# Adder layers: one tile per tap, cut to the rows and columns inside the image, with the tap sums of y spread by DMA

### What is the reference?

```python
def adder_conv(x, w):
    """AdderNet 3x3 conv, stride 1, pad 1: out = -sum |patch - weight| (L1 distance)."""
    ...
    def per_channel(wc):
        return -jnp.sum(jnp.abs(p - wc[None, :, None]), axis=1)
    out = lax.map(per_channel, wf)
...
out = adder_conv(shift_conv(x, w_shift1, stride=1), w_add1)
out = jax.nn.relu(batchnorm(out, bn1_gamma, bn1_beta))
out = adder_conv(shift_conv(out, w_shift2, stride=1), w_add2)
out = batchnorm(out, bn2_gamma, bn2_beta)
return jax.nn.relu(out + residual)
```

### What does the change do?

A step takes 4 channels of every group, and every tap is a tile of its own: 36 per channel in nine quads, 14 by ScalarE and 22 by VectorE, which no longer adds tiles up. A tile holds only the rows and columns for which its tap reads inside the image, and y has no padding. The four tiles of a quad have the same shape. What the pixels outside the image contribute, and the `- y - w` part, come from 18 rows (`planes`): nine with ones on each tap's outside pixels, nine with the channel sum of y as each tap sees it. TensorE makes that sum in 7 matmuls for the next chunk, ScalarE copies it to SBUF, nine DMAs spread it, and the matmuls that open the sums of a chunk multiply the 18 rows by weights made once per layer. The next convolution comes in 7 pieces, copied by ScalarE instead of VectorE. GpSimd's sums and the matmuls that closed a chunk are gone, and the second layer's normalise is one ScalarE instruction.

```diff
-JS = 2
+JS = 4
 STEPS = PER_GROUP // JS
-ACT_TAPS = 4
 ACT_SLOTS, DVE_SLOTS = 5, 6
-TILES = (
-    "021000110101300",
-    "003011020010110",
-    "210100102000021",
-    "000212001021001",
+CHANNEL = (
+    ((N, N, N, N), "vavv"),
+    ((MID, MID, MID, MID), "avav"),
+    ((NW, NW, NE, NW), "vvav"),
+    ((WEST, WEST, WEST, WEST), "vava"),
+    ((NE, NE, NW, NE), "avvv"),
+    ((EAST, EAST, EAST, EAST), "vava"),
+    ((SW, SE, SW, SW), "avva"),
+    ((S, S, S, S), "vvav"),
+    ((SE, SW, SE, SE), "avva"),
 )
...
+def rows_within(tap):
+    dy = tap // 3 - 1
+    return (IMGS if dy < 0 else 0), (ROWS - IMGS if dy > 0 else ROWS)
+def cols_within(tap):
+    dx = tap % 3 - 1
+    return (1 if dx < 0 else 0), (W - 1 if dx > 0 else W)
...
+    for p in range(JS):
+        first.append(len(quads))
+        for taps, makers in CHANNEL:
+            q, quad = len(quads), []
+            for g, (tap, maker) in enumerate(zip(taps, makers)):
+                tiles = act if maker == "a" else dve
+                quad.append((len(tiles), maker, p, tap))
+                tiles.append((q, p, g, tap))
+            quads.append(quad)
+        last.append(len(quads) - 1)
...
-        y = [sb(f"y{i}", [C, HP * IMGS, WP]) for i in range(2)]
-        xin = sb("xin", [C, HP * IMGS, WP])
-        box = sb("box", [C, PIX])
...
+        def window(buf, tap):
+            (r0, r1), (c0, c1) = rows_within(tap), cols_within(tap)
+            up, left = (tap // 3 - 1) * IMGS, tap % 3 - 1
+            return buf[:, r0 + up:r1 + up, c0 + left:c1 + left]
+        def tile_of(ring, slot, tap):
+            (r0, r1), (c0, c1) = rows_within(tap), cols_within(tap)
+            return ring[:, slot, 0:(r1 - r0) * (c1 - c0)].rearrange("p (r w) -> p r w", w=c1 - c0)
+        def bank_rows(tap, b):
+            r0, r1 = rows_within(tap)
+            return max(r0, b * BANK_ROWS), min(r1, (b + 1) * BANK_ROWS)
+        def bank_out(g, tap, b):
+            (r0, r1), (c0, c1) = bank_rows(tap, b), cols_within(tap)
+            return rows_of(dist[PER_GROUP * g:PER_GROUP * (g + 1), b, :])[:, r0 - b * BANK_ROWS:r1 - b * BANK_ROWS, c0:c1]
+        def bank_in(tile, tap, b):
+            (r0, r1), (first, _) = bank_rows(tap, b), rows_within(tap)
+            return tile[:, r0 - first:r1 - first, :]
...
+            def spread_sums(c):
+                sp.wait_ge(sum_kept, BANKS * (c + 1))
+                for tap in range(TAPS):
+                    (r0, r1), (c0, c1) = rows_within(tap), cols_within(tap)
+                    sp.dma_start(plane(TAPS + tap)[:, r0:r1, c0:c1], window(plane(SUM_ROW), tap)).then_inc(planes_in, 16)
...
-                src = window(y[parity], ACT_TAPS)
-                for n in range(BOX_STEPS):
-                    if n:
-                        pool.wait_ge(boxed, c * BOX_STEPS + n)
-                        src = rows_of(box[:, :])
-                    pool.tensor_tensor(rows_of(box[:, :]), src, window(y[parity], ACT_TAPS + 1 + n), ALU.add)\
-                        .then_inc(boxed, 1)
...
-                    tap = taps[0]
-                    ins = dve.tensor_scalar(tile, window(y[parity], tap), w_now[:, p, g, tap:tap + 1], None, ALU.max)
-                    for tap in taps[1:]:
-                        ins.then_inc(dve_base, 1)
-                        sums += 1
-                        dve.wait_ge(dve_base, u * DVE_SUMS + sums)
-                        ins = dve.scalar_tensor_tensor(tile, window(y[parity], tap), w_now[:, p, g, tap:tap + 1], tile,
-                                                       ALU.max, ALU.add)
-                    ins.then_inc(dve_tiles, 1)
-                if more:
-                    dve.wait_ge(piece_done, BANKS + u + 1)
-                    dve.tensor_copy(y[1 - parity][:, bass.ds(jj * PIECE_ROWS + IMGS, PIECE_ROWS), 1:1 + W],
-                                    rows_of(piece_ps)).then_inc(piece_kept, 1)
+                    dve.tensor_scalar(tile_of(dve_ring, DVE_SLOT[t], tap), window(y[parity], tap), w_now[:, p, g, tap:tap + 1],
+                                      None, ALU.max).then_inc(dve_tiles, 1)
...
-                    dve.wait_ge(sums_done, c * BANKS + b + 1)
-                    dve.tensor_scalar(box[:, b * BANK_PIX:(b + 1) * BANK_PIX], dist[:, b, :], wsum[:, 0:1], None, ALU.add)\
-                        .then_inc(dve_kept, 1)
+                    dve.tensor_copy(out_now[:, b * BANK_PIX:(b + 1) * BANK_PIX], dist[:, b, :]).then_inc(dve_kept, 1)
...
+            def keep_piece(c, parity, jj):
+                act.wait_ge(piece_done, (c + 1) * BANKS + jj)
+                act.activation(y[1 - parity][:, bass.ds((jj - 1) * BANK_ROWS, BANK_ROWS), :], rows_of(piece_ps), ACT.Copy)\
+                    .then_inc(piece_kept, 1)
+            def keep_sum(c, jj):
+                act.wait_ge(sum_done, (c + 1) * BANKS + jj)
+                act.activation(planes[SUM_ROW:SUM_ROW + 1, bass.ds((jj - 1) * BANK_PIX, BANK_PIX)], sum_ps[0:1, :], ACT.Copy)\
+                    .then_inc(sum_kept, 1)
...
-                    act.activation(rows_of(act_ring[:, ACT_SLOT[t], :]), window(y[parity], tap), ACT.Abs,
+                    act.activation(tile_of(act_ring, ACT_SLOT[t], tap), window(y[parity], tap), ACT.Abs,
...
+            def next_sum(c, parity, jj):
+                pe.wait_ge(piece_kept, BANKS * (c + 1) + jj)
+                pe.matmul(rows_of(sum_ps), ones[:, :], y[1 - parity][:, bass.ds((jj - 1) * BANK_ROWS, BANK_ROWS), :],
+                          start=True, stop=True).then_inc(sum_done, 1)
...
-                        for g, (t, is_act, p) in enumerate(quad):
-                            tile = act_ring[:, ACT_SLOT[t], :] if is_act else dve_ring[:, DVE_SLOT[t], :]
-                            last = pe.matmul(dist[PER_GROUP * g:PER_GROUP * (g + 1), b, :],
-                                             pick[:, p, 0 if is_act else 1, :],
-                                             tile[:, b * BANK_PIX:(b + 1) * BANK_PIX], start=False, stop=False,
-                                             skip_group_check=True)
+                        for g, (t, maker, p, tap) in enumerate(quad):
+                            tile = tile_of(act_ring, ACT_SLOT[t], tap) if maker == "a" else tile_of(dve_ring, DVE_SLOT[t], tap)
+                            last = pe.matmul(bank_out(g, tap, b), pick[:, p, 0 if maker == "a" else 1, :],
+                                             bank_in(tile, tap, b), start=False, stop=False, skip_group_check=True)
...
-                    pe.matmul(dist[:, b, 0:1], zeros[:, :], ones[0:1, 0:1], start=True, stop=False,
-                              skip_group_check=True)
+                    pe.matmul(dist[:, b, :], planes_w[:, :], planes[0:2 * TAPS, b * BANK_PIX:(b + 1) * BANK_PIX],
+                              start=True, stop=False, skip_group_check=True)
...
-            def close_sums(c):
-                pe.wait_ge(boxed, c * BOX_STEPS + BOX_STEPS)
-                for b in range(BANKS):
-                    pe.matmul(dist[:, b, :], ones[:, :], box[:, b * BANK_PIX:(b + 1) * BANK_PIX], start=False,
-                              stop=True, skip_group_check=True).then_inc(sums_done, 1)
```

More of the change, by code:

```diff
@@ L13 @@
 H = W = 28
-HP, WP = H + 2, W + 2
+HP = H + 2
 TAPS = 9
@@ L52, in plan @@
+BY_MAX = tuple(tuple(sorted(taps[g] for taps, makers in CHANNEL if makers[g] == "v")) for g in range(GROUPS))
+PIECE_AT, SUM_AT = 20, 45
+SUM_QUAD = 18
+SUM_ROW = 32
+def rows_within(tap):
[4 more added lines that the diff above has]
+    return (1 if dx < 0 else 0), (W - 1 if dx > 0 else W)
 def plan():
-    taps_done = [0] * GROUPS
-    kind_done = [[0, 0] for _ in range(GROUPS)]
     quads, act, dve = [], [], []
-    first, last = [len(TILES[0])] * JS, [0] * JS
@@ L59, in plan @@
-    for q in range(len(TILES[0])):
-        quad = []
-        for g in range(GROUPS):
[L62 to L77, removed]
@@ L78, in plan @@
-    assert taps_done == [JS * TAPS] * GROUPS
+    first, last = [], []
+    for p in range(JS):
[8 more added lines that the diff above has]
+        last.append(len(quads) - 1)
+        for g in range(GROUPS):
+            seen = [quad[g][3] for quad in quads[first[p]:]]
+            assert sorted(seen) == list(range(TAPS))
@@ L133, in adder_layer @@
         dve_ring = sb("dve_ring", [C, DVE_SLOTS, PIX])
-        y = [sb(f"y{i}", [C, HP * IMGS, WP]) for i in range(2)]
-        xin = sb("xin", [C, HP * IMGS, WP])
-        box = sb("box", [C, PIX])
+        y = [sb(f"y{i}", [C, ROWS, W]) for i in range(2)]
+        xin = sb("xin", [C, HP * IMGS, W])
         wadd = sb("wadd", [C, GROUPS, PER_GROUP, TAPS])
@@ L141, in adder_layer @@
         pick = sb("pick", [C, JS, 2, PER_GROUP])
[L142 to L145, removed]
+        tap_strip = sb("tap_strip", [C, 2, 4 * TAPS - 1])
+        ones = sb("ones", [C, PER_GROUP])
+        planes = sb("planes", [SUM_ROW + 1, PIX])
+        planes_w = sb("planes_w", [2 * TAPS, C])
         wraw = act_ring[:, 0, 0:TAPS * C]
@@ L150, in adder_layer @@
```

(186 more changed lines are left out.)

74 lines of the change are left out of this document (36 added, 38 removed).

### What did one profiled run look like?

How to read it: one execution, slowest core, us unless ns; L and a number is a source line. 1 busy time by engine, 2 the same in 40 slices (tenths; PEclk the granted TensorE clock), 3 DMA queues, 4 the chain that set the end, 5 groups by cost and what they waited for, 6 DMA issues and landing times. The chain is left out here.

```text
span 26065.0 us, 513350 instructions
## 1 busy us (share of the span) xinstructions
PE 23375.4 (90%) x227104; PEld 8589.6 (33%) x227104; DVE 24995.4 (96%) x14480; ACT 23743.9 (91%) x9699; POOL 3398.7 (13%) x1783
## 2 busy tenths in 40 slices
PE   8989899898989999897998989899898989989798
PEld 3333333333333333222333333333333333322366
DVE  8999999999999999998999999999999999999766
ACT  8999999999999999997999999999999999999633
POOL 1111111111111111111111111111111111111100
PEclk9999999999999999999999999999999999999999
DMA  0000000000000000000000000000000000000000
GB/s 8 2 6 0 5 2 3 4 0 6 2 6 0 2 3 0 3 2 10 2 2 6 2 6 2 6 2 2 6 2 6 2 6 2 2 3 0 13 26 24
DMA packets 256436, 120.22 MB, mean 5 GB/s; under 512 B 233352, under 2 KB 240816, under 8 KB 253744
## 3 DMA queue, kind: packets, MB, share of 16 engines
q1 hardware_dynamic: 254768, 93.11, 2.6%
HBM read 54.56 MB, written 38.54 MB: 4 GB/s over the span
## 5 line engine op out<-in xcount | busy, mean ns | idle before, releaser
L416 ACT ACTIVATE l_act_ring<-l_y,l_w_now 128x3136 f32<-128x3136 f32 x8192 | 23152.1, 2912 | 1275.9 <-PE l_psum L486 1098.8
L486 PE MATMUL l_psum<-l_dve_ring,l_pick 128*32 128x448 f32 x100352 | 21015.3, 544 | 1109.6 <-ACT l_act_ring L416 764.8
L486 PE MATMUL l_psum<-l_act_ring,l_pick 128*32 128x448 f32 x114688 | 21024.8, 546 | 931.1 <-DVE l_dve_ring L360 467.3
L355 DVE TENSOR_SCALAR l_dve_ring<-l_y,l_w_now 128x3136 f32<-128x3136 f32 x7168 | 13092.2, 1876 | 279.3 <-PE l_psum L486 269.1
L360 DVE SCALAR_TENSOR_TENSOR l_dve_ring<-l_y,l_w_now,l_dve_ring 128x3136 f32<-128x3136 f32 x3072 | 10924.8, 3556 | 108.8
L486 PEld LDWEIGHTS l_psum<-l_act_ring,l_pick 128*32 128x32 f32 x114688 | 6300.1, 111 | 8386.8 <-issue 6649.8
L486 PEld LDWEIGHTS l_psum<-l_dve_ring,l_pick 128*32 128x32 f32 x100352 | 6194.5, 110 | 7751.5 <-issue 6711.0
L282 POOL COPY l_w_now<-l_wadd 128x36 f32 (+1 forms) x512 | 903.2, 1764 | 20973.4 <-PE l_psum L486 20973.1
L285 POOL COPY l_pick<-l_strip 128x32 f32 (+1 forms) x1024 | 1746.6, 1734 | 0.0
L456 PE MATMUL l_psum<-l_xin,l_wq 128*128 (+2 forms) x4284 | 878.8, 362 | 379.5 <-issue 243.2
L456 PEld LDWEIGHTS l_psum<-l_xin,l_wq 128*128 128x128 f32 x4284 | 762.1, 200 | 600.0 <-issue 553.2
(11 more groups left out here) (133 smaller groups left out, 3095.2 us busy)
## 6 DMA issues: line engine op xcount, KB each, us to landing
l_xin<-x SPq DMA_DIRECT2D x32, 392.0 KB, 7.8
kept<-l_box SPq DMA_DIRECT2D x8, 1568.0 KB, 5.1
l_xin<-kept SPq DMA_DIRECT2D x8, 1568.0 KB, 14.5
kept<-l_box SPq DMA_DIRECT2D x32, 392.0 KB, 17.3
t_conv_in<-kept SPq DMA_DIRECT2D x32, 392.0 KB, 3.3
t_x_in<-x SPq DMA_DIRECT2D x32, 392.0 KB, 3.9
out<-t_out_ch SPq DMA_DIRECT2D x32, 392.0 KB, 2.4
l_act_ring<-w_shift SPq DMA_DIRECT2D x2, 576.0 KB, 3.7
```

Of the source, the lines that this page charges most:

```text
L355: ins = dve.tensor_scalar(tile, window(y[parity], tap), w_now[:, p, g, tap:tap + 1], None, ALU.max)
L416: act.activation(rows_of(act_ring[:, ACT_SLOT[t], :]), window(y[parity], tap), ACT.Abs, bias=w_now[:, p, g, tap:tap + 1], scale=-1.0).then ...
L486: last = pe.matmul(dist[PER_GROUP * g:PER_GROUP * (g + 1), b, :], pick[:, p, 0 if is_act else 1, :], tile[:, b * BANK_PIX:(b + 1) * BANK_P ...
```

### What were the times without the change?

| | before |
|---|---|
| median of 3 runs | 26125.08 us (26097.33 to 26167.82) |
| span of the profiled execution | 26065.0 us |
| TensorE busy | 23375.4 us, 90% |
| VectorE busy | 24995.4 us, 96% |
| ScalarE busy | 23743.9 us, 91% |
| GpSimd busy | 3398.7 us, 13% |
| granted TensorE clock | 9 tenths or more in all 40 slices |

### Did it help?

Slower: a run takes 0.74% more time than it did.

The changed kernel takes 26324.29 us (median of 4 runs, 26316.16 to 26336.27) against 26137.01 us for the kernel before (4 runs); the ratio is 1.0074, 95% interval 1.0059 to 1.0088. It is slower by 187 us. The forecast was 25950 us, faster.

A forecast was written before the change was run, and what follows sets the result against it. TensorE was to become the bound, at 45.1 us a channel and 1508 us a chunk against 1515.5; -98 (fourteen chunks) - 110 (last chunks) + 40 (plane setup) = -170 us gave 25950 us, range 25680 to 26480.

The forecast's parts named there:

- the bound moves: Adder layers: the bound moves from VectorE and ScalarE to TensorE, nearly unbroken, the makers having 12% in reserve.
- the quads cost 45.1 us: TensorE, per channel of every group: nine trimmed quads hold 8.58 quads' worth of columns, 8.58 x 5.26 = 45.1 us.
- The pace of half passes: TensorE: where tiles are ready, the next half pass starts every 0.375 us, across quad borders too; a full quad costs 5.26 us.
- The surcharge per quad border: TensorE: each quad border or narrow half pass might cost more; 0.12 us for each of 4,608 quads, +550 us; slower 0.27.
- The makers: VectorE's 22 maxima per channel make about 39.5 us, ScalarE's 14 tiles about 39 us.
- Per chunk ... together 1508 us: One chunk on TensorE: 1443 quads, 46 pieces, 5 sums, 5 opening matmuls, 9 turn and slot waits; 1508 against 1515.5 us.
- the turn and waits for ring slots: Change of chunk on TensorE, with waits for free ring slots: 9 us per chunk, beside 5 for opening matmuls.
- the comparison with 1515.5 us: Old kernel's chunk, 1515.5 us, set against 1508 after: fourteen chunks save 7 us each.
- 47.4 us a channel: Old kernel: a 1515.5 us chunk over its 32 channels, set beside VectorE's 46.9 us and ScalarE's about 46 us.
- The strongest way that the forecast named to a slower kernel: TensorE as bound: dearer quad borders or narrow half passes, or rings starving it now and then; 26500 us; slower 0.27.

### Why was the prediction wrong?

**Main cause.** The change moved the bound from VectorE to TensorE, and TensorE's load for a channel of every group, with its share of the next convolution, is larger than what VectorE needed before. The nine trimmed quads take 45.1 us, a piece of the convolution and a sum of y add 1.9, so that an ordinary step of four channels takes 188.24 us at best (measured with TensorE's loop of steps written out), 47.06 a channel. The kernel before had 91.89 us for two, 45.94 a channel. When TensorE left out one of seven banks in every quad, with all tiles still made, the kernel fell from 26324 to 22914 us; with full tiles instead of trimmed ones, nine quads at 5.26 us, it rose to 27418. VectorE's 4561 us less of busy time (24995.4 to 20433.9) turned into idle time.

**Right: the bound moves, and the quads cost 45.1 us.** The pace of half passes, read off the old trace across the border of two quads, held for narrow ones too: 5.26, 5.07 and 4.90 us. The surcharge per quad border that the forecast named as its main risk did not come. The makers were put at 39.5 and 39 us a channel and took 37.7 and 38.1.

**Wrong: "Per chunk ... together 1508 us".** The forecast added up a chunk from its quads, the pieces of the next convolution, the sums of y, the opening matmuls and 9 us for the turn and waits for ring slots. Measured, a middle chunk takes 1544 us. Term by term for layer 1: quads 1444 (forecast 1443), pieces 7 x 6.87 = 48 (46), sums 5 (5), but jumps 15 (nothing), and the turn with its opening matmuls and the late load 30 (14, with the opening at 5). The two terms that failed, loop jumps put at nothing and the turn put at 14 us, hold 31 of the 36 us.

- *Jumps.* The forecast took the columns of a piece and left out the loop around it. TensorE's branch at a step's end takes 3.3 to 3.9 us on its sequencer. The matmuls behind it begin 1.75 us late and break off once more for up to 0.99 us. With the loop written out the kernel took 26065.3 us instead of 26324.3, and the gaps were gone. The Trainium skill, "Runtime: NRT & Kernel Launch", section "Instruction fetch mechanics", says that a taken branch breaks the sequential prefetch of instructions; the trace agrees: the pages count 2306 instruction packets with the loop and 2086 without it, and the idle time goes with them. The same edit took 204 us off the kernel before, so the jumps explain only 259 - 204 = 55 us of the 187.
- *Turn.* The first step of a chunk takes 196.6 us, which is 16 more than its quads. TensorE waits 3.48 us while ScalarE ends a tile of 2.91 us before it copies the sums; then its clock stands at 0.50 for 16 us, so the 14 opening half passes take 10.8 us and the first quads are slow too. No run changed the turn, so how the 16 us divide between wait and clock is not shown.
- *Late load.* Sums and next input share a buffer now, so the load waits for the statistics, which VectorE computes after 88 tiles: it is issued 190 us after the store, and the first piece waits 11.2 us for it. With the statistics computed after 12 tiles that wait was gone, but the kernel took 26267.7 us, only 57 less: the wait was 7 to 8.6 us in layer 2 from the start, and the step that received the statistics got 2 to 4 us longer. Where the rest went isn't settled.

**Wrong: the comparison with 1515.5 us.** The forecast read 47.4 us a channel as VectorE's pace. It was 45.94 in ordinary steps, plus some 24 us per chunk in which VectorE was slow while GpSimd added up y, plus the turn and jumps. So what the change really had to beat with TensorE's 47.06 was 45.94. With TensorE's loop written out in both kernels, a middle chunk of layer 1 takes 1529 us after the change and 1505 before. Of these 23 us, the ordinary pace costs 36 (1.12 us for each of 32 channels), the dearer turn with its late load 13, and the slow steps beside GpSimd, now gone, give 25 back. In layer 2, whose turn was dearer before, the same distance is 6 us. The average over a chunk had hidden all three.

**The strongest way that the forecast named to a slower kernel** had the right side for a wrong reason. It expected dearer quad borders or rings that starve TensorE, with 26500 us; the quads kept their pace, and TensorE's idle time before them was only 27 us in the whole run. That the measured 26324 us lies near that figure is luck.

### What carries over to other kernels?

Relieving the busiest engine by giving a second one more work is worth at most the second one's remaining slack, so add up that engine's whole new load, with what it does beside the changed part, and compare it with the clean steps of the old kernel and not with an average over its turns. On the engine that becomes the bound, loop jumps and waits at turns count in full: look before for its branches, its "issue" gaps and its instruction packets, over the whole run and not in one window, and mind that a longer loop body may change them. Rings of one or two quads pass on an even saving, not one piled up in a single place.
